# Own-weight layers with 512-column products; low parts of the masked layer on GpSimd

## The edit

- Own layers: the high and the low part of a batch's values lie side by side in SBUF, so the high weight now takes both in one matmul of 512 columns, into a whole bank, and the low weight takes the high values in one of 256 columns into the bank's first half (`two`). A tile now fills two banks, one for each batch, and four such pairs of banks go round in place of eight single banks.
- So a finished tile has two halves to be added: the first as before, the second by a new VectorE instruction (`drain_low`), 16 to an own layer.
- The low parts of the masked layer's results are made by GpSimd (`masked_lo`) in place of VectorE (`result_lo`, 16 to a layer), and its base weights are loaded by SyncE's queue in place of GpSimd's.
- The second low-rank factors of a group are loaded once, as 64x1024, and split by two instructions on each of ScalarE and VectorE (before: 16 on ScalarE and eight on VectorE, each for 128 or 64 rows of one batch); they pass through HBM into their place for both shared layers.
- At the start the first two weight units come in two parts each (before: the first in four), and GpSimd's queue loads the second batch's inputs with four transfers in place of eight. Some stores of results move within GpSimd's queue.

The diff, cut to its core:

```diff
-LORA_B_FROM = (3, 11)
+LORA_B_AT = {3: 8, 1: 9}
+COPIES = 4
...
-FIRST_PARTS = 4
+IN_PARTS = 2
...
-        banks = [ctx.enter_context(nc.psum_tensor(f"bank{i}", [P, N], F32)) for i in range(8)]
+        bank_pairs = [ctx.enter_context(nc.psum_tensor(f"bank_pair{i}", [P, 2 * N], F32)) for i in range(4)]
+        banks = [bank_pairs[i // 2][:, i % 2 * N:(i % 2 + 1) * N] for i in range(8)]
...
+        def both_parts(s, k, b):
+            return act[s][:, k * 2 * N + b * 2 * TOKENS:k * 2 * N + (b + 1) * 2 * TOKENS]
...
+        def factors(ap, layer, at):
+            n = 2 * at + (0 if layer == 3 else 1)
+            return ap[0:QUAD * RANK, n * D:(n + 1) * D]
...
-        def own_bank(layer, t):
-            return banks[(t + (4 if layer == 2 else 0)) % 8]
+        def own_pair_at(layer, t):
+            return (t + layer) % 4
+        def own_pair(layer, t, h):
+            return bank_pairs[own_pair_at(layer, t)][:, :].rearrange("p (b h n) -> p b h n", b=PAIR, h=2)[:, :, h, :]
...
                         lora_loaded, 16)
-            def load_lora_b(g, layer, table):
-                rows = rows_of(g, 1 + layer // 2, table.shape[0])
+            def load_lora_b(g):
+                if g:
+                    sp.wait_ge(lora_added, 4 * HT * 2 * g)
+                for layer, table in ((3, lb3), (1, lb1)):
+                    rows = rows_of(g, 1 + layer // 2, table.shape[0])
+                    for b in range(QUAD):
+                        sp.dma_start(factors(lora_b_raw, layer, 0)[b:QUAD * RANK:QUAD, :],
+                                     pick(table, rows[b])).then_inc(lora_b_loaded, 16)
+            def reload_lora_b(g, layer, b):
                 if layer == 1:
-                    sp.wait_ge(lora_b_kept, 16 * QUAD * (g + 1))
-                elif g:
-                    sp.wait_ge(lora_added, 4 * HT * 2 * g)
-                for b in range(QUAD):
-                    sp.dma_start(lora_b_raw[:, b * D:(b + 1) * D], pick(table, rows[b])).then_inc(lora_b_loaded, 16)
-            def reload_lora_b(g, b):
-                sp.wait_ge(lora_added, 4 * HT * (2 * g + 1))
-                sp.dma_start(lora_b[:, b * D:(b + 1) * D].bitcast(F32), kept_b[:, b * D:(b + 1) * D]).then_inc(
-                    lora_b_ready, 16)
+                    sp.wait_ge(lora_b_kept, 2 * 2 * COPIES * 16 * (g + 1))
+                else:
+                    sp.wait_ge(lora_added, 4 * HT * (2 * g + 1))
+                sp.dma_start(lora_b[:, b * D:(b + 1) * D].bitcast(F32), kept_b[layer // 2].rearrange(
+                    "h c r n -> (h c r) n")[:, b * D:(b + 1) * D]).then_inc(lora_b_ready, 16)
...
+            def load_w2(g, w):
+                j, o = 1 - w // OT, w % OT
+                if w >= AUX:
+                    sp.wait_ge(merged, OWN * g + PAIR * (w - AUX + 1))
+                else:
+                    sp.wait_ge(summed_weights, len(SUMMED) * g + SUMMED.index(("S4", 0)) + 1)
+                sp.dma_start(aux_slot(w % AUX)[:, 0:P], kept_diag[:, o * P:(o + 1) * P]).then_inc(
+                    w2_loaded[w % AUX], 16)
+                sp.dma_start(aux_slot(w % AUX)[:, P:UNIT], w2[o, :, :]).then_inc(w2_loaded[w % AUX], 16)
...
+                    if i == 2:
+                        for w in range(AUX):
+                            load_w2(g, w)
+                    if i % 2 and AUX <= (i + 1) // 2 < TILES:
+                        load_w2(g, (i + 1) // 2)
                     load_mask(g, i)
...
-            def load_w2(g, w):
-                j, o = 1 - w // OT, w % OT
-                if w >= AUX:
-                    pool.wait_ge(merged, OWN * g + PAIR * (w - AUX + 1))
-                else:
-                    pool.wait_ge(summed_weights, len(SUMMED) * g + SUMMED.index(("S4", 0)) + 1)
-                pool.dma_start(aux_slot(w % AUX)[:, 0:P], kept_diag[:, o * P:(o + 1) * P]).then_inc(
-                    w2_loaded[w % AUX], 16)
-                pool.dma_start(aux_slot(w % AUX)[:, P:UNIT], w2[o, :, :]).then_inc(w2_loaded[w % AUX], 16)
-            def keep_lora_b(g, b):
-                n = 2 * QUAD * g + b + 1
-                pool.wait_ge(lora_b_top, n)
-                pool.wait_ge(lora_b_lo, n)
-                if g:
-                    pool.wait_ge(lora_b_ready, 16 * QUAD * g)
-                pool.dma_start(kept_b[:, b * D:(b + 1) * D], lora_b[:, b * D:(b + 1) * D].bitcast(F32)).then_inc(
-                    lora_b_kept, 16)
-            def masked_weights(g, first):
-                for w in range(first, TILES):
-                    load_w2(g, w)
+            def masked_lo(g, t):
+                j, o = 1 - t // OT, t % OT
+                pool.wait_ge(own_hi, own_tiles(g, 2) + t + 1)
+                s = SLOTS[g, 3][o // HT + 1, j + 1]
+                nc.gpsimd.tensor_tensor(part(s, o % HT, 1), by_batch(val_tile(o, j)), part(s, o % HT, 0).bitcast(F32),
+                                        ALU.subtract).then_inc(own_split, 1)
+            def keep_lora_b(g):
+                for n, layer in enumerate((3, 1)):
+                    pool.wait_ge(lora_b_lo, 2 * g + n + 1)
+                    for h in range(2):
+                        for c in range(COPIES):
+                            pool.dma_start(kept_b[layer // 2][h, c, :, :].rearrange("r (b d) -> (r b) d", b=QUAD),
+                                           factors(lora_b, layer, 1 - h).bitcast(F32)).then_inc(lora_b_kept, 16)
...
-            masked_weights(0, AUX)
-            after = {AT["S1", 0]: (1, 1), AT["S4", 1]: (2, 2), AT["A22", 1]: (1, 2)}
+            for t in range(TILES):
+                masked_lo(0, t)
...
-            masked_weights(1, 0)
+            keep_lora_b(1)
+            for t in range(TILES):
+                masked_lo(1, t)
...
             def masked_drain(g, t):
                 j, o = 1 - t // OT, t % OT
                 act_e.wait_ge(units_done, unit(g, 2, 2 * t + 1) + 1)
-                identity(val_tile(o, j), own_bank(2, t)[:, :],
-                         bias[:, OT + o:OT + o + 1]).then_inc(own_drained, 1)
+                identity(by_batch(val_tile(o, j)), own_pair(2, t, 0),
+                         bias[:, OT + o:OT + o + 1]).then_inc(half_drained, 1)
...
-            def lora_b_part(g, layer, b):
-                n = 2 * QUAD * g + (QUAD if layer == 1 else 0) + b
-                cols = slice(b * D, (b + 1) * D)
-                act_e.wait_ge(lora_b_loaded, 16 * (n - b + QUAD))
-                if n:
-                    act_e.wait_ge(lora_b_lo, n)
-                copy(lora_h[P // 2:P, :], lora_b_raw[P // 2:P, cols], LORA_SCALE[layer]).then_inc(lora_b_hi, 1)
+            def lora_b_part(g, layer):
+                act_e.wait_ge(lora_b_loaded, 2 * QUAD * 16 * (g + 1))
+                copy(factors(lora_b, layer, 1), factors(lora_b_raw, layer, 0), LORA_SCALE[layer]).then_inc(lora_b_hi, 1)
...
-                        if i == 2 * t + HI - 1 and t:
-                            if layer == 2:
-                                masked_drain(g, t - 1)
-                            result_hi(g, layer, t - 1)
+                        if i == 2 * t + HI - 1 and t and layer == 2:
+                            masked_drain(g, t - 1)
                         if layer == 2 and i + AHEAD < OWN:
                             sign(g, i + AHEAD)
+                    if t:
+                        result_hi(g, layer, t - 1)
...
-                tt(val_tile(o, j), own_bank(0, t)[:, :], val_tile(o, j), ALU.add).then_inc(own_drained, 1)
+                tt(by_batch(val_tile(o, j)), own_pair(0, t, 0), by_batch(val_tile(o, j)), ALU.add).then_inc(half_drained, 1)
+            def drain_low(g, layer, t):
+                j, o = 1 - t // OT, t % OT
+                dve.wait_ge(half_drained, own_tiles(g, layer) + t + 1)
+                tt(by_batch(val_tile(o, j)), own_pair(layer, t, 1), by_batch(val_tile(o, j)), ALU.add).then_inc(own_drained, 1)
...
-                            result_lo(g, layer, t - 1)
+                            drain_low(g, layer, t - 1)
+                    if layer == 0 and t:
+                        result_lo(g, layer, t - 1)
...
+            def two(dst, u, col, moving, moving_hi, start, stop):
+                lhs_hi = hi_slot(u)[:, col * P:(col + 1) * P]
+                lhs_lo = lo_slot(u)[:, col * P:(col + 1) * P]
+                nc.tensor.matmul(dst, lhs_hi, moving, start=start, stop=False)
+                return nc.tensor.matmul(dst[:, 0:TOKENS], lhs_lo, moving_hi, start=False, stop=stop)
...
                 for i in range(OWN):
                     t, b = own_at(g, layer, i)
                     j, o = 1 - t // OT, t % OT
-                    if b == 0 and t >= 8:
-                        pe.wait_ge(own_drained, own_tiles(g, layer) + t - 8 + 1)
+                    if b == 0 and t >= 4:
+                        pe.wait_ge(own_drained, own_tiles(g, layer) + t - 4 + 1)
                     elif b == 0 and (g or layer):
-                        l = 1 if layer == 2 else 3
```

(144 more changed lines are left out.)

28 lines of the change are left out of this document (11 added, 17 removed).

## The computation

```python
def _L0_cond_ref(x, weight, adapter_ids):
    w = weight[adapter_ids]
    return jnp.einsum('bsi,boi->bso', x, w)

def _L1_cond_ref(x, adapter_mapping, W, b, lora_As, lora_Bs):
    base_out = jnp.einsum('bti,oi->bto', x, W) + b
    lora_h = jnp.einsum('bti,bir->btr', x, lora_As[adapter_mapping])
    return base_out + jnp.einsum('btr,bro->bto', lora_h, lora_Bs[adapter_mapping]) * 2.0

def _L2_cond_ref(hidden_states, W, b, coeff, mask):
    output = jnp.einsum('bsi,oi->bso', hidden_states, W) + b
    sign = (2 * mask - 1).astype(hidden_states.dtype)
    return output + jnp.einsum('bsi,bio->bso', hidden_states, sign) * coeff[:, None, None]

def _L3_cond_ref(x, adapter_ids, base_weight, base_bias, lora_A_w, lora_B_w):
    result = jnp.einsum('bsd,od->bso', x, base_weight) + base_bias
    h = jnp.einsum('bsd,brd->bsr', x, lora_A_w[adapter_ids])
    return result + jnp.einsum('bsr,bor->bso', h, lora_B_w[adapter_ids])

x = x + _L0_cond_ref(x, L0_cond_weight, itok_B_3_7)
x = x + _L1_cond_ref(x, itok_B_0_23, L1_cond_W, L1_cond_b, L1_cond_lora_As, L1_cond_lora_Bs)
x = x + _L2_cond_ref(x, L2_cond_W, L2_cond_b, condB_coeff, mask)
x = x + _L3_cond_ref(x, itok_B_6_15, L3_cond_base_weight, L3_cond_base_bias, L3_cond_lora_A_w, L3_cond_lora_B_w)
```

## Where the time went without the edit

| what | before |
|---|---|
| time, median of 3 | 739.8 us |
| the profiled execution's own time | 737.22 us |
| its span | 735.4 us |
| TensorE busy | 726.4 us (99%), 4811 matmuls |
| TensorE weight loads | 668.9 us (91%) |
| VectorE busy | 533.6 us (73%) |
| ScalarE busy | 433.5 us (59%) |
| GpSimd busy | 100.9 us (14%) |
| mean granted clock of TensorE | 0.997 |
| DMA moved | 200.12 MB, 272 GB/s |

### One profiled run, no edit

How to read it: one execution, slowest core, us unless ns; L and a number is a source line. 1 busy time by engine, 2 the same in 40 slices (tenths; PEclk the granted TensorE clock), 3 DMA queues, 4 the chain that set the end, 5 groups by cost and what they waited for, 6 DMA issues and landing times.

```text
span 735.4 us, 12175 instructions
## 1 busy us (share of the span) xinstructions
PE 726.4 (99%) x4811; PEld 668.9 (91%) x4811; DVE 533.6 (73%) x594; ACT 433.5 (59%) x541; POOL 100.9 (14%) x193
## 2 busy tenths in 40 slices
PE   7999999999999999999999999999999999999998
PEld 6999998888999999888899999888889999988886
DVE  5798789957898997993747969582289799748022
ACT  5596766545598986545326948433358799643210
POOL 4000011131021101140530200000001112001010
PEclk9999999999999999999999999999999999999999
DMA  8997788598589879689999996735547898764542
GB/s 296 385 393 248 273 282 345 168 354 308 168 275 378 284 248 356 252 306 405 359 388 401 296 350 203 266 105 205 201 134 254 311 322 276 260 224 168 188 138 107
DMA packets 61548, 200.12 MB, mean 272 GB/s; under 512 B 7779, under 2 KB 15203, under 8 KB 61491
## 3 DMA queue, kind: packets, MB, share of 16 engines
q1 hardware_dynamic: 43666, 134.50, 51.9%
q0 software_dynamic: 17248, 64.32, 23.9%
q10 hardware_dynamic: 576, 0.52, 0.2%
HBM read 156.84 MB, written 42.47 MB: 271 GB/s over the span
## 4 chain that ended last, share of the span: by engine, by line
PE 94%; DMA 3%; SPq 1%; DVE 1%; issue 0%; ACT 0%
PE bank L1204 30%; PE bank L1205 29%; PE bank L1206 29%; PE bank L1273 4%; DMA w_lo_f<-w_dram 2%; PE bank L1280 2%; DVE w_lo L863 0%; SPq L366 0%; SPq L331 0%; ACT w_hi L585 0%; SPq L422 0%; DMA ids_sb<-ids_dram 0%; DVE lora_b L1014 0%; DVE val L1002 0%; DVE val L925 0%
## 5 line engine op out<-in xcount | busy, mean ns | idle before, releaser
L1204 PE MATMUL bank<-act,w_hi 128*128 128x256 f32 (+1 forms) x1472 | 466.0, 317 | 3.9 <-DVE w_lo L863 3.5
L1205 PE MATMUL bank<-act,w_hi 128*128 128x256 f32 (+1 forms) x1472 | 465.4, 316 | 0.0
L1206 PE MATMUL bank<-act,w_lo 128*128 128x256 f32 (+1 forms) x1472 | 464.7, 316 | 0.0
L1204 PEld LDWEIGHTS bank<-act,w_hi 128*128 128x128 f32 x1472 | 281.5, 191 | 21.6 <-DVE w_lo L863 3.9
L1206 PEld LDWEIGHTS bank<-act,w_lo 128*128 128x128 f32 x1472 | 281.5, 191 | 17.9
L1205 PEld LDWEIGHTS bank<-act,w_hi 128*128 128x128 f32 x1472 | 281.7, 191 | 15.8
L863 DVE TENSOR_TENSOR w_lo<-w_lo_f,w_hi 128x1024 fp32r<-128x1024 f32 x147 | 179.2, 1221 | 54.3 <-ACT w_hi L585 54.2
L585 ACT ACTIVATE w_hi<-w_lo_f 128x1024 fp32r<-128x1024 f32 (+1 forms) x151 | 155.7, 1033 | 67.7 <-PE bank L1206 27.0
L582 ACT ACTIVATE val<-bank,bias 128x512 f32<-128x512 f32 x96 | 64.1, 681 | 90.0 <-PE bank L1206 89.9
L910 DVE SCALAR_TENSOR_TENSOR w_lo_f<-w_lo_f,coeff_sb,aux 128x1024 f32<-128x1024 f32 x64 | 82.0, 1281 | 29.5 <-ACT w_lo_f L614 27.4
L585 ACT ACTIVATE act<-val 128x512 fp32r<-128x512 f32 (+1 forms) x120 | 71.2, 599 | 54.3 <-DVE val L1002 25.4
(11 more groups left out here) (46 smaller groups left out, 315.7 us busy)
## 6 DMA issues: line engine op xcount, KB each, us to landing
w_lo_f<-w_dram SPq DMA_DIRECT2D x91, 512.0 KB, 6.6
w_lo_f<-mask_dram SPq DMA_DIRECT2D x64, 512.0 KB, 4.5
kept_hi<-w_hi POOLq DMA_DIRECT2D x28, 512.0 KB, 6.8
kept_lo<-w_lo POOLq DMA_DIRECT2D x28, 512.0 KB, 8.5
aux<-w_dram POOLq DMA_DIRECT2D x32, 448.0 KB, 5.0
w_lo<-kept_lo SPq DMA_DIRECT2D x28, 512.0 KB, 3.6
w_hi<-kept_hi SPq DMA_DIRECT2D x28, 512.0 KB, 4.5
lora_b_f<-lb_dram SPq DMA_DIRECT2D x16, 512.0 KB, 6.3
```

What stands on the lines that cost most here:

```text
L1204: nc.tensor.matmul(dst, lhs_hi, moving_hi, start=start, stop=False, skip_group_check=more)
L1205: nc.tensor.matmul(dst, lhs_hi, moving_lo, start=False, stop=False, skip_group_check=more)
L1206: return nc.tensor.matmul(dst, lhs_lo, moving_hi, start=False, stop=stop, skip_group_check=more)
```

## Measured

Change in run time: +7.0%.

The change made the kernel slower: 790.1 us (median of 4 runs, 789.45 to 790.18) against 738.9 us for the kernel before, a ratio of 1.0699 with a 95% interval of 1.0677 to 1.072. The profiled execution's span is 788.4 us, 53.0 us more than before.

A forecast was written before the change was run, and what follows sets the result against it. TensorE, busy 99% of the span, was taken as the bound, with VectorE becoming it in the masked layer. 739.8 - 6.6 (layer 0, twice) - 4 (masked layers) = 729 us, put at 730, range 725 to 755.

The forecast's parts named there:

- the order of SyncE's queue: Load queues: the prediction counted start, queue order and factors together as nothing to about 1 us.
- GpSimd and VectorE hold each other up: Masked layers: GpSimd's subtraction stalls VectorE, up to 21 us each, about 12 reaching TensorE, so 753 us; slower overall 0.34.
- The gain from 512 columns: Own layers: a product falls from 360 to 347 ns, 13 us over 1024 products, about 3.3 us per layer.
- VectorE bounds the masked layer: Masked layers: VectorE needs 5.69 us a tile against TensorE's 5.55 after, so of 2 x 3.3 us gain 4 count.
- start and factors: Kernel start and second low-rank factors: with queue order, predicted to change the time by nothing to about 1 us.

## Afterwards

### Why the prediction was wrong

It forecast 730 us, between 725 and 755 us, and faster; the kernel took 790.1 us, 7% more than before.

**The step that failed: the order of SyncE's queue was put at "nothing to about 1 us".** It costs 44 us, and it is the main cause. SyncE's queue works through its issues in the order of the program: in the changed kernel's chain each mask's transfer begins only behind the two issues of a base weight (0.33 and 0.43 us). Each base-weight load of the masked layer waits in this queue for the merge that frees its buffer (154.8 us in all), and the mask loads for the next two units stand behind that wait. The merge after next needs such a mask. So merge (1.3 us), issue, mask transfer (4.3 to 4.9 us in seven turns) and sign (1.07 us) follow each other with nothing overlapped: 7.9 us for a tile, where TensorE needs 350 ns x 16 = 5.6 us. The mask ring had seven slots, but the loads no longer ran ahead to fill them. From 198.8 to 295.2 us the merge that closes a tile comes every 8.0 us in the mean of twelve tiles. TensorE took 5.76 us for a tile before, so that is 12 x 2.3 = 27 us, and the first masked layer's products took 26.5 us more. With nothing but these loads moved to SyncE's queue, the kernel before took 789.7 us. With them alone moved back out of the changed kernel it took 745.9 us, and with them left in SyncE's queue but two mask loads later 749.6 us. The signs of the risk were in the diff: a wait on VectorE's progress had moved into a queue that until then waited in this layer only for TensorE's freed slots, and the load behind it feeds the same VectorE instruction.

**GpSimd and VectorE hold each other up: right in kind, sized too large, and ranked as the strongest way to the other side.** The prediction counted 1.38 us more of VectorE for a tile and about 12 us for each masked layer. With the base weights on GpSimd's queue, a merge that starts during GpSimd's subtraction takes 2.31 us and ends 1.08 us after it; a merge that starts outside takes 1.28 us. That is 1.03 us, but it met only 23 of the 64 merges, 23.7 us in all. VectorE is freed of 32 x 0.69 = 22 us by the move, so it has no gain from it. In the middle of the layer, where every second merge is held up, VectorE needs 6.29 us for a tile, and 5.86 us when it makes the low parts itself; without the holding up it would be 6.29 - 1.03 = 5.26 us, an estimate from these numbers. Moving the subtractions back to VectorE changed 745.9 us to 739.1 us, 6.8 us for both layers together. With the loop in place, moving them back did not help at all: 795.7 us. The Trainium skill (SBUF — State Buffer, Who interferes with whom) says that a VectorE instruction with two SBUF inputs contends with a GpSimd instruction that reads SBUF, that the claim is exclusive, and that the order of issue decides which of the two blocks; the trace agrees, as the merges that start second end 1.07 to 1.09 us after GpSimd. A price for the rule alone would not have found the main cause.

**The gain from 512 columns: sized too large.** The prediction took 227 + 120 = 347 ns for a product against 360 ns, 13 us in all. Alternating 512 and 256 columns, the product took 350 ns in a part of the first own layer of the changed kernel. With the base weights back on GpSimd's queue and the low parts back on VectorE, the 256 products of group 1's first own layer started within 90.1 us, 353 ns a product (2 matmuls), where the kernel before took 92.5 us, 362 ns a product (3 matmuls). So 1024 products give about 9 us at most, and 2.4 us in this layer. The time from the first low-rank product of the shared layer ahead to that of the shared layer behind became only 0.9 us shorter: 1.1 us went into a wait for VectorE at a later low-rank product of the shared layer ahead, which had not been there.

**VectorE bounds the masked layer: right, but with a time for a tile that was too long.** The prediction added recorded durations, 5.69 us for a tile, and saw no room beside TensorE's 5.76 us. The records of successive VectorE instructions overlap, though, so its pace is the distance from start to start. In the middle of the first masked layer the kernel before started a tile's merges 5.26 us apart (first and last line), so VectorE had 0.5 us of room:

```profile
239.65 1.28 DVE L910 SCALAR_TENSOR_TENSOR w_lo_f<-w_lo_f,coeff_sb,aux 128x1024 f32<-128x1024 f32 x1
242.58 1.28 DVE L910 SCALAR_TENSOR_TENSOR w_lo_f<-w_lo_f,coeff_sb,aux 128x1024 f32<-128x1024 f32 x1
244.91 1.28 DVE L910 SCALAR_TENSOR_TENSOR w_lo_f<-w_lo_f,coeff_sb,aux 128x1024 f32<-128x1024 f32 x1
```

With queue and subtraction back in their places, only the second drain comes on top, and the same distance is 5.86 us, above the 5.6 us that TensorE needs:

```profile
246.49 1.28 DVE L933 SCALAR_TENSOR_TENSOR w_lo_f<-w_lo_f,coeff_sb,aux 128x1024 f32<-128x1024 f32 x1
249.43 1.28 DVE L933 SCALAR_TENSOR_TENSOR w_lo_f<-w_lo_f,coeff_sb,aux 128x1024 f32<-128x1024 f32 x1
252.35 1.28 DVE L933 SCALAR_TENSOR_TENSOR w_lo_f<-w_lo_f,coeff_sb,aux 128x1024 f32<-128x1024 f32 x1
```

So TensorE had no gain in the masked layers; they became slower. The time from the start of the first of a masked layer's 256 products to that of the last shows it (us, one profiled execution each; before, group 0's are the 91.8 us from 192.5 to 284.3 us, and its first own layer's products started from 7.5 to 104.7 us):

| kernel | group 0 | group 1 |
|---|---|---|
| before | 91.8 | 91.8 |
| changed, base weights on GpSimd's queue and low parts on VectorE | 93.0 | 93.2 |
| changed, base weights on GpSimd's queue, low parts on GpSimd | 96.8 | 95.6 |
| changed | 118.3 | 117.8 |

With the base weights on GpSimd's queue and the low parts on VectorE, the kernel also lost 2.8 us in the shared layer ahead of the first masked layer: a low-rank product waited there for VectorE, which had stood 3.06 us for a shared weight whose transfer took 17.57 us, issued just behind the reloads of the factors. With the low parts on GpSimd the wait was 2.2 us, in the changed kernel 1.1 us, and before there was none. The prediction had put start and factors at 1 us at the most; that the factors' new way is the cause was not tested by itself. The medians are 739.1 us against 739.0 us of the kernel before: even without loop and GpSimd the change would have gained nothing that can be measured.

In sum, of the 51 us: 44 us by the wait ahead of the mask loads, 7 us by the subtraction on GpSimd, and nothing from the rest, where the gain in the own layers and the price of the rest cancel. These shares hold for taking the parts out in this order. Put alone on the kernel before, the moved loads cost 50.7 us, and while the loop set the pace, the subtraction on GpSimd cost nothing.

### What to carry to other kernels

When a load moves to another engine's queue, write down what its wait needs and what stands behind it. If a load behind it feeds the instruction that it waits for, count the time of one turn of the loop and hold it against the time of the bound engine for the same work. A ring of buffers only helps as far as the queue may run ahead, and moving the waiting load a few places later can open the loop. Work moved off a full engine should be compared with what the new engine holds up there, not with its own idle time. And whether an engine is full is read from the distance of its starts, not from the sum of its recorded durations.

### What the runs showed of the hardware

- A GpSimd subtraction of 128x512 with fp32 inputs took 1.29 us at the least and 1.54 us in the middle, against 0.69 us on VectorE.
- Gaps in the loop also cost clock. Before, the granted clock was 1.00 through the masked layers. In the changed kernel TensorE was busy 0.80 us from 232 to 236 us, with one gap of 3.20 us. The granted clock then fell from 1.00 (2.4 GHz) to 0.50 (1.2 GHz) from 236 to 240 us, where a product took 0.64 us from start to start in place of 0.35 us, and was back at 1.00 from 242 us on. It fell once more in this layer (0.83 from 270 to 280 us), but stayed at 1.00 over the gap of 1.87 us at 257.5 us.

```profile
230.00:240.00 10.00, 6.80 (x28) 5.60 (x27) 6.37 (x5) 6.13 (x8) 1.53 (x1) 0.73 0.59 219
240.00:250.00 10.00, 9.58 (x52) 8.16 (x50) 8.36 (x8) 7.15 (x10) 1.54 (x1) 0.93 0.55 193
250.00:260.00 10.00, 6.68 (x35) 5.45 (x36) 8.20 (x7) 6.93 (x9) 2.70 (x2) 1.00 0.69 238
```

How much of the 51 us the clock takes for itself was not separated: while the loop sets the pace, slower matmuls partly fill what would be waiting.
